# A two-matmul kernel on eight cores: first chunk of x in two loads, the first parts in three groups of products, the second weight in half loads, the last unit in two halves

## What was changed

The first chunk of x is loaded and converted in two pieces: tile 0 (128 columns), then the other three tiles; the first product waits for the first piece alone. Parts 0, 1 and 2 run as three groups of four products (all high-high, then all high-low, then all low-high), each group with its own wait; before, only part 0 ran so, and parts 1 and 2 waited for both halves at their start. The blocks of w2 are loaded in two halves of 512 KB, one step of the stream apart, and behind the load of w of the same step instead of ahead of it. The load of the labels moves from the fifth place to behind the load of part 4. The last output unit is computed, scaled and stored in two halves of 256 columns.

```diff
--- before.py
+++ after.py
@@ -60,6 +60,7 @@
 
     together = PARTS - SPLIT
     RESULTS = 8
+    EARLY = 3
 
 
     x_by = [1, 2, 3, 5, 6, 8, 9, 11, 12, 14, 15, 16]
@@ -81,6 +82,11 @@
     at = y_tops_from + NT
     late = NB - LATE
     piece_at.update({at: ("top", late), at + 1: ("top", late + 1), at + 2: ("inverse", late), at + 3: ("mult", late)})
+    w2_half_at = {A_AT - RAW + n: divmod(n, 2) for n in range(4)}
+    w2_half_at.update({A_AT + 1: (2, 0), A_AT + 2: (2, 1)})
+    for i, (kind, j) in piece_at.items():
+        if kind == "mult" and j + W2_RAW < NB:
+            w2_half_at.update({i: (j + W2_RAW, 0), i + 1: (j + W2_RAW, 1)})
     scaled_at = {piece[1]: i for i, piece in piece_at.items() if piece[0] == "mult"}
 
 
@@ -88,7 +94,9 @@
                   6: [("inverse", late + 2)], 7: [("mult", late + 2)], 8: [("inverse", late + 3)],
                   9: [("mult", late + 3)]}
 
-    out_units = [(q, t) for t in range(NT) for q in range(2)] + [(q, t) for q in range(2, NQ) for t in range(NT)]
+    whole = [(q, t) for t in range(NT) for q in range(2)] + [(q, t) for q in range(2, NQ) for t in range(NT)]
+    out_units = [(q, t, 0, BANK) for q, t in whole[:-1]]
+    out_units += [(*whole[-1], h * BANK // 2, (h + 1) * BANK // 2) for h in range(2)]
 
     with ExitStack() as ctx:
         base = [SCRATCH + 128]
@@ -156,6 +164,8 @@
         w_loaded = [sem(f"w_loaded{n}") for n in range(RAW)]
         w2_loaded = [sem(f"w2_loaded{n}") for n in range(W2_RAW)]
         x_again_loaded = [sem(f"x_again_loaded{t}") for t in range(NT)]
+        x_first_loaded = sem("x_first_loaded")
+        x_first_ready = sem("x_first_ready")
         x_high_ready = sem("x_high_ready")
         x_low_ready = sem("x_low_ready")
         w_high_ready = sem("w_high_ready")
@@ -212,17 +222,18 @@
             def load_x(c):
                 sp.dma_start(x_raw[:, c, :], x_turned[c]).then_inc(x_loaded[c], DMA)
 
-            def load_w2(j):
+            def load_w2(j, h):
                 if j >= W2_RAW:
                     sp.wait_ge(w2_scaled, j - W2_RAW + 1)
-                sp.dma_start(w2_raw[:, j % W2_RAW, :, :, :].rearrange("p g n i -> p (g n i)"), w2[j]
-                             ).then_inc(w2_loaded[j % W2_RAW], DMA)
+                pairs = slice(h * PAIRS // 2, (h + 1) * PAIRS // 2)
+                sp.dma_start(w2_raw[:, j % W2_RAW, pairs, :, :].rearrange("p g n i -> p (g n i)"),
+                             w2[j, :, h * D // 2:(h + 1) * D // 2]).then_inc(w2_loaded[j % W2_RAW], DMA)
 
             load_w(0)
-            load_x(0)
+            sp.dma_start(x_raw[:, 0, 0:P], x_turned[0, :, 0:P]).then_inc(x_first_loaded, DMA)
+            sp.dma_start(x_raw[:, 0, P:T], x_turned[0, :, P:T]).then_inc(x_loaded[0], DMA)
             load_w(1)
             load_x(1)
-            sp.dma_start(labels[:, :], label).then_inc(label_loaded, DMA)
             load_w(2)
             load_x(2)
             for i in range(3, len(x_after)):
@@ -231,23 +242,19 @@
                 for c in x_after[i]:
                     load_x(c)
                 load_w(i)
+                if i == LEAD + 1:
+                    sp.dma_start(labels[:, :], label).then_inc(label_loaded, DMA)
             for i in range(len(x_after) - RAW, STREAM):
-                if i == A_AT - RAW:
-                    load_w2(0)
-                if i == A_AT - 3:
-                    load_w2(1)
                 if i + RAW < STREAM and i + RAW >= len(x_after):
                     load_w(i + RAW)
-                if i == A_AT + 1:
-                    load_w2(2)
-                if piece_at.get(i, ("", 0))[0] == "mult" and piece_at[i][1] + W2_RAW < NB:
-                    load_w2(piece_at[i][1] + W2_RAW)
+                if i in w2_half_at:
+                    load_w2(*w2_half_at[i])
             for t in range(NT):
                 sp.wait_ge(y_done, 3 * NT + t + 1)
                 sp.dma_start(x_again[t][:, :], x[t * P:(t + 1) * P, :]).then_inc(x_again_loaded[t], DMA)
-            for n, (q, t) in enumerate(out_units):
+            for n, (q, t, lo, hi) in enumerate(out_units):
                 sp.wait_ge(result_ready, n + 1)
-                sp.dma_start(out[t * P:(t + 1) * P, q * BANK:(q + 1) * BANK], result[n % RESULTS][:, :]
+                sp.dma_start(out[t * P:(t + 1) * P, q * BANK + lo:q * BANK + hi], result[n % RESULTS][:, lo:hi]
                              ).then_inc(result_stored[n % RESULTS], DMA)
             for n in range(RESULTS):
                 sp.wait_ge(result_stored[n], DMA * len(range(n, len(out_units), RESULTS)))
@@ -290,6 +297,13 @@
                 copy(x_split[:, :, 0, c, :], x_raw[:, c, :].rearrange("p (t n) -> p t n", t=NT), ACT.Copy
                      ).then_inc(x_high_ready, 1)
 
+            def x_first():
+                act.wait_ge(x_first_loaded, DMA)
+                copy(x_split[:, 0, 0, 0, :], x_raw[:, 0, 0:P], ACT.Copy).then_inc(x_first_ready, 1)
+                act.wait_ge(x_loaded[0], DMA)
+                copy(x_split[:, 1:NT, 0, 0, :], x_raw[:, 0, P:T].rearrange("p (t n) -> p t n", t=NT - 1), ACT.Copy
+                     ).then_inc(x_high_ready, 1)
+
             def w_high(i):
                 act.wait_ge(w_loaded[i % RAW], DMA * (i // RAW + 1))
                 if i >= SPLIT:
@@ -320,7 +334,10 @@
                 w_high(i)
                 if i < len(x_after):
                     for c in x_after[i]:
-                        x_high(c)
+                        if c:
+                            x_high(c)
+                        else:
+                            x_first()
                 if i == A_AT:
                     act.wait_ge(a_loaded, DMA)
                     copy(a_halves[:, :, 0, :], a_raw[:, :, :], ACT.Copy).then_inc(a_high_ready, 1)
@@ -351,6 +368,8 @@
             step = Steps(dve, dve_step)
 
             def x_low(c):
+                if c == 0:
+                    dve.wait_ge(x_first_ready, 1)
                 dve.wait_ge(x_high_ready, c + 1)
                 v.tensor_tensor(x_split[:, :, 1, c, :], x_raw[:, c, :].rearrange("p (t n) -> p t n", t=NT),
                                 x_split[:, :, 0, c, :].bitcast(F32), ALU.subtract).then_inc(x_low_ready, 1)
@@ -381,7 +400,7 @@
                 last.then_inc(low_stack_ready, 1)
 
             def w2_top(j):
-                dve.wait_ge(w2_loaded[j % W2_RAW], DMA * (j // W2_RAW + 1))
+                dve.wait_ge(w2_loaded[j % W2_RAW], 2 * DMA * (j // W2_RAW + 1))
                 if j >= 2:
                     dve.wait_ge(w2_top_ready, j - 1)
                 v.tensor_reduce(w2_part[:, j % 2, :], w2_raw[:, j % W2_RAW, :, :, :].rearrange("p g n i -> p n g i"),
@@ -433,17 +452,18 @@
                               banks[2 * (t % 2) + 1][:, :].bitcast(I16)).then_inc(y_late_taken, 1)
 
             def finish(n):
-                q, t = out_units[n]
-                cols = slice(q * BANK, (q + 1) * BANK)
+                q, t, lo, hi = out_units[n]
+                cols = slice(q * BANK + lo, q * BANK + hi)
+                part = result[n % RESULTS][:, lo:hi]
                 dve.wait_ge(o_done, n + 1)
                 if n >= RESULTS:
                     dve.wait_ge(result_stored[n % RESULTS], DMA * (n // RESULTS))
-                v.scalar_tensor_tensor(out=result[n % RESULTS][:, :], in0=out_bank(n)[:, :],
+                v.scalar_tensor_tensor(out=part, in0=out_bank(n)[:, lo:hi],
                                        scalar=y_scale[:, t:t + 1], in1=w2_scale[:, cols], op0=ALU.mult, op1=ALU.mult
                                        ).then_inc(o_taken, 1)
                 dve.wait_ge(o_taken, n + 1)
                 dve.wait_ge(x_again_loaded[t], DMA)
-                v.tensor_tensor(result[n % RESULTS][:, :], result[n % RESULTS][:, :], x_again[t][:, cols], ALU.add
+                v.tensor_tensor(part, part, x_again[t][:, cols], ALU.add
                                 ).then_inc(result_ready, 1)
 
             does = {"top": w2_top, "inverse": w2_inverses, "mult": w2_mult, "y_top": y_top}
@@ -490,18 +510,21 @@
                 mm(bank[:, :], x_split[:, t, 0, c, :], w_split[:, s, 1, :], start=False, stop=False)
                 return mm(bank[:, :], x_split[:, t, 1, c, :], w_split[:, s, 0, :], start=False, stop=False)
 
-            def first_part():
-                s = slice(0, 1)
-                pe.wait_ge(w_high_ready, 1)
-                pe.wait_ge(x_high_ready, 1)
+            def early_part(i):
+                s = i % SPLIT
+                pe.wait_ge(w_high_ready, i + 1)
+                if i == 0:
+                    pe.wait_ge(x_first_ready, 1)
                 for t in range(NT):
-                    mm(y_bank(0, t)[:, :], x_split[:, t, 0, 0, :], w_split[:, 0, 0, :], start=True, stop=False)
-                pe.wait_ge(w_low_ready, 1)
+                    if i or t == 1:
+                        pe.wait_ge(x_high_ready, i + 1)
+                    mm(y_bank(0, t)[:, :], x_split[:, t, 0, i, :], w_split[:, s, 0, :], start=i == 0, stop=False)
```

(14 more changed lines are left out.)

## The program it belongs to

```python
y = x @ weight.T + 0.5 * (x @ lora_A[label]) @ lora_B_w.T        # float32
w_int8, w_scale = quantize_rows(ffn_weight)                       # |max| of each row / 127
y_int8, y_scale = quantize_rows(y)
out = x + (y_int8 @ w_int8.T) * y_scale * w_scale.T
```

## Baseline

| | |
|---|---|
| time, median of 3 runs | 261.96 us (261.64 to 263.09) |
| the profiled execution: its own time / span of its slowest core | 260.79 us / 259.0 us |
| spans of the 8 cores | 256.5 to 259.0 us |
| PE (TensorE matmul) busy | 248.2 us, 96% |
| DVE (VectorE) busy | 186.7 us, 72% |
| ACT (ScalarE) busy | 96.8 us, 37% |
| chain that ended last | PE 92%, DMA 5%, DVE 1%, SPq 1% |
| DMA | 47.64 MB, mean 184 GB/s |

### One profiled run, no edit

One profiled execution on the slowest core, in us unless ns is written; L12 is line 12 of the kernel. 1 busy time (PEld: TensorE's weight loads), 2 busy tenths in 40 slices (PEclk: granted clock), 3 DMA queues, 4 the chain that ended last, 5 costly groups with the idle time before them and its releaser, 6 DMA issues.

```text
span 259.0 us, 2973 instructions; the slowest of 8 cores (256.5 to 259.0 us)
## 1 busy us (share of the span) xinstructions
PE 248.2 (96%) x1138; PEld 181.3 (70%) x1138; DVE 186.7 (72%) x216; ACT 96.8 (37%) x123; POOL 20.8 (8%) x29
## 2 busy tenths in 40 slices
PE   0999999999999999999999999999999999999993
PEld 0788876568888888888888888888886644444441
DVE  2535466978797987997987976897278559997442
ACT  3625442217636245654244275211546302022000
POOL 0510000200100300301101100020000000200000
PEclk9999999999999999999999999999999999999999
DMA  7789999955849859679588488522469622111222
GB/s 157 247 228 252 238 279 314 299 163 182 221 143 287 232 147 266 201 197 274 169 236 240 145 247 226 167 91 68 134 163 302 228 81 84 59 70 74 84 81 81
DMA packets 17518, 47.64 MB, mean 184 GB/s; under 512 B 2080, under 2 KB 2080, under 8 KB 14944
## 3 DMA queue, kind: packets, MB, share of 16 engines
q1 hardware_dynamic: 17424, 47.19, 62.1%
q0 software_dynamic: 80, 0.26, 0.3%
HBM read 43.25 MB, written 4.19 MB: 183 GB/s over the span
## 4 chain that ended last, share of the span: by engine, by line
PE 92%; DMA 5%; DVE 1%; SPq 1%; ACT 0%; issue 0%
PE bank L572 21%; PE bank L489 21%; PE bank L490 21%; PE bank L491 21%; DMA w_raw<-w 3%; PE bank L528 3%; DMA x_raw<-x_turned 2%; PE bank L488 1%; PE bank L558 1%; PE bank L498 1%; PE bank L501 1%; PE bank L504 0%; PE bank L535 0%; SPq L210 0%; DVE result L441 0%; DVE w_split L366 0%
## 5 line engine op out<-in xcount | busy, mean ns | idle before, releaser
L489 PE MATMUL bank<-w_split,x_split 128*128 128x512 f32 x252 | 98.5, 391 | 0.5 <-DVE w_split L366 0.5
L491 PE MATMUL bank<-w_split,x_split 128*128 128x512 f32 x252 | 98.1, 389 | 0.0
L490 PE MATMUL bank<-w_split,x_split 128*128 128x512 f32 x252 | 98.1, 389 | 0.0
L297 ACT ACTIVATE w_split<-w_raw 128x512 fp32r<-128x512 f32 x68 | 43.0, 632 | 98.4 <-PE bank L491 72.7
L366 DVE TENSOR_TENSOR w_split<-w_raw,w_split 128x512 fp32r<-128x512 f32 x64 | 43.8, 684 | 45.6 <-ACT w_split L297 45.4
L572 PE MATMUL bank<-w_ints,y_turned 128*128 128x512 bf16 x256 | 55.7, 379 | 0.0
L489 PEld LDWEIGHTS bank<-w_split,x_split 128*128 128x128 f32 x252 | 47.3, 188 | 12.0 <-DVE w_split L366 1.4
L491 PEld LDWEIGHTS bank<-w_split,x_split 128*128 128x128 f32 x252 | 47.3, 188 | 9.9
L490 PEld LDWEIGHTS bank<-w_split,x_split 128*128 128x128 f32 x252 | 47.3, 188 | 9.7
L572 PEld LDWEIGHTS bank<-w_ints,y_turned 128*128 128x128 bf16 x256 | 24.9, 98 | 29.5
L303 ACT ACTIVATE w_ints<-w_ints 128x2048 bf16<-128x2048 int16 x16 | 30.4, 1902 | 26.9 <-DVE w_ints L403 26.9
(11 more groups left out here) (42 smaller groups left out, 75.9 us busy)
## 6 DMA issues: line engine op xcount, KB each, us to landing
w_raw<-w SPq DMA_DIRECT2D x68, 256.0 KB, 5.1
w_raw<-w SPq DMA_DIRECT2D x16, 1024.0 KB, 7.2
x_raw<-x_turned SPq DMA_DIRECT2D x16, 256.0 KB, 4.8
x_again<-x SPq DMA_DIRECT2D x4, 1024.0 KB, 8.2
out<-result SPq DMA_DIRECT2D x16, 256.0 KB, 2.2
labels<-label SPq DMA_DIRECT2D x1, 0.5 KB, 5.7
a_raw<-lora_a,a_row POOLq DMA_INDIRECT x1, 5.3
```

The lines of the kernel that those rows point to most:

```text
L297: copy(w_split[:, i % SPLIT, 0, :], w_raw[:, i % RAW, :], ACT.Copy).then_inc(w_high_ready, 1)
L489: mm(bank[:, :], x_split[:, t, 0, c, :], w_split[:, s, 0, :], start=c == 0, stop=False)
L490: mm(bank[:, :], x_split[:, t, 0, c, :], w_split[:, s, 1, :], start=False, stop=False)
L491: return mm(bank[:, :], x_split[:, t, 1, c, :], w_split[:, s, 0, :], start=False, stop=False)
```

## A guess before measuring

The prediction took TensorE to bound the kernel, with VectorE's two steps on the last unit and its store ending the chain. 0.8 + 0.4 + 0.75, about 1.95 us off 261.96, gave 260.0 us, stated as 260.1; range 258.9 to 261.8 us.

## On the chip

Change in run time: -0.63%.

The changed kernel takes 260.22 us in the median of 19 runs; the kernel before takes 261.94 us in as many. The ratio is 0.9937 with a 95% interval of 0.9921 to 0.9952: 0.6% faster, 1.7 us. The forecast was 260.1 us.

A forecast was written before the change was run, and what follows sets the result against it.

The forecast's parts named there:

- the start: First chunk of x: product 0 near 4.6 us, other quarters near 5.75 us, one slow product and 0.35 us saved; 0.8 us less.
- the middle: Load of w after the LoRA step: with w first and half loads between, TensorE's stall goes; 0.4 us less.
- the finer waits of parts 1 and 2: Waits per group in parts 1 and 2: they find their data ready and give nothing.
- The end: Behind the last product: VectorE's steps shrink to about 0.4 and 0.35 us, last store carries half the bytes; 0.75 us less.
- the additional weight loads hide: Last unit in halves: extra weight loads, 57 ns each, cost TensorE next to nothing; a half product needs 108 ns.
- The rival of the forecast: First 40 us: smaller descriptors and added issues delay x and w, new stalls of 2 us or more, 262.6 us; slower: 0.06.

## Afterwards

### Why the time came out as forecast, and one step did not

The change made the kernel 1.7 us faster, 0.6%, as forecast. The main cause is shown by adding its parts one after another on one chip at the full clock: the kernel before took 261.50 us; with the second weight in half loads behind w alone it took 260.48 us; with the last output unit in two halves as well 259.36 us; with the change of the start added, the whole change, 260.03 us. Two parts gain, 0.8 to 1.0 and 0.8 to 1.1 us (mean span of all cores, and median time). The third, forecast to gain, does not: it measured 0.4 to 0.7 us more. The sum of the forecast came out by luck: it counted 0.8 us for the start that were not there, and half of what the middle gave.

**The start: forecast 0.8 us less, measured 0.4 to 0.7 us more at the full clock. This step failed.** That the 0.8 us were not gained is shown. The size of the loss is not: its standard error is 0.16 us on the 0.4 us of mean span, and with this change alone, on a chip that granted 0.92 of the clock, the ratio to the kernel before was 0.9990 (0.9946 to 1.0035). The forecast let a quarter load of x land sooner, product 0 start near 4.6 us, the other products at 5.75 us, and the stretch of slow products end sooner.
- Product 0 did start earlier, at 4.83 us in the mean of 24 cores against 5.32 us in 56 cores with one load. But little of that came from the small load: ScalarE converts w until about 4.3 us first, and on 18 of the 24 cores the quarter was converted right behind it. Its conversion started only 0.16 us earlier than that of the whole chunk had (4.39 against 4.55 us); the rest is its length, 0.3 instead of 0.63 us.
- The other three quarters came from a second load, issued 0.47 us later (1.63 against 1.16 us), and their conversion started at 5.37 us, 0.8 us after that of the whole chunk. TensorE stood idle behind product 0 for up to 1.4 us, and the second group of four products started at 7.39 instead of 7.16 us. Product 1 itself started only 0.08 us later (5.96 against 5.88 us). The rest is that the first product after a start or a gap takes longer, 0.56 us to the next one instead of 0.43, and a gap behind the early product 0 makes that happen twice.
- The early product brought no earlier full pace. Products stood 0.43 us apart in the first stretch and 0.23 us after it, the two levels of 1.2 and 2.4 GHz (512 columns take 427 ns at the lower). From the start of the second group to that of part 1 it took 3.08 us with two loads and 3.14 us with one. So the later start of the second group is carried on to part 1: 10.47 against 10.30 us. The Trainium skill ("TensorE: Matmul & The Clock Gate", section "Wait — 56ns, not 53.3ns?") gives starts 426.7 ns apart for 512 columns at the lower level and 215.7 ns at the upper; the trace agrees, with 1.71 us for four and 3.45 us for sixteen bfloat16 products, while the float32 products here stood 227 ns apart.
- Counter-check: with the chunk in one load and still converted in two pieces, the pieces were converted from 4.45 and 4.66 us, part 1 started at 9.78 us, and the kernel took 285.5 us where the one with no change of the start took 286.04 us, on a chip that granted 0.89 of the clock. In the mean span of all cores the two lie 0.39 us apart (standard error 0.14 us). The start of part 1, 0.5 us earlier than in the 56 cores with one load and one conversion (standard error 0.15 us), shows that the shorter first conversion helps and that the second load spoils it. What it is worth in time is not settled: the two kernels also differ in the waits of parts 1 and 2, every run on that chip had half of its cores at a clock of 0.87 and the others at 0.91, and at the full clock this was not tried.
- The later start of part 1, 0.17 us with a standard error of 0.12 us, is about half of the 0.4 us of mean span. On 7 of the 24 cores (18 of the 56 with one load) the slow products went on past it. At the full clock alone the start of part 3, behind all slow products, was 16.24 us (16 cores, two loads) against 15.78 us (24 cores, one load), with standard errors of 0.14 and 0.09 us, the size of the whole loss; over all chips it was 16.06 against 15.89 us. Why the full pace came later in those executions stays open.
- The forecast also held that the finer waits of parts 1 and 2 give nothing. That was so on the slowest core that was read, not on all: without them TensorE waited 0.2 to 1.0 us for x ahead of part 1 or of part 2 on 8 of 48 cores, with them on 1 of 40 (0.4 us). In the mean that is 0.1 us. The groups and the later load of the labels were not run alone.

**The middle: forecast 0.4 us less, measured 0.8 to 1.0 us less. Right mechanism, half the size.** In the kernel before, part 12 of w was issued at 31.24 us right behind a block of 1 MB of the second weight and reached ScalarE after 8.96 us, too late for TensorE. With w ahead and half blocks between, it was converted at 38.0 instead of 40.2 us, and TensorE's idle time from 36 to 46 us, 0.3 to 1.1 us on six of eight cores before, was gone: in all traces together 11 of 24 cores had such a wait with whole blocks, none of 64 with half loads. The size was read from the slowest core alone, and the forecast put its whole idle time here; it had 0.4 us there and 0.5 us in all, while four others had 0.6 to 1.1 us there. The mean over the eight cores, 0.5 us, still leaves 0.3 us of the 0.8 us of mean span that no wait in the trace shows; the profiled execution of before (260.79 us) was 1.1 us under its median, so its stalls may have been shorter than usual, which is not shown.

The Trainium skill ("DMA: Bandwidth & Descriptors", section "Queues, rings and completion order") says that each of the DMA engines consumes the descriptors of one queue in ring order; by that rule a load behind a big block waits for it, and the trace agrees, with the 8.96 us above. No kernel had the order or the halving alone, but the loads point to the order: all 11 waits stood ahead of part 12, whose load took 8.69 us to land behind the whole block and 5.67 us ahead of the half blocks, while the load of part 13, behind one half block instead of a whole one, took 8.26 us where it had taken 9.00.

The gain in time was seen at the full clock only. On a chip that granted 0.92 of it the half loads gave nothing that could be told from noise, though the interval also holds the 0.4% of the full clock (ratio 0.9988, 0.9950 to 1.0026); on one that granted 0.89 the half loads and the last unit together gave 0.7 us, what the last unit gives alone. That TensorE asks for w more slowly there is the likely reason, not a shown one.

**The end: forecast 0.75 us less, measured 0.8 us less.** From VectorE's first step behind the last product to the end of the span 4.11 us became 3.31 us in the mean of the cores. VectorE's two steps went from 0.76 and 0.69 us to 0.49 and 0.42 us, 0.54 us less where the forecast had 0.70 (0.4 and 0.35; so they shrink by less than half), and the stretch of the store, 128 instead of 256 KB, gave 0.26 us where the sum left 0.05. Here too a term that was too high and one that was too low came out near the sum. That the additional weight loads hide was right: the last 14 units took 48.40 instead of 48.36 us. With this change alone that time was 3.33 us as well.

**The rival of the forecast,** new stalls in the first 40 us from smaller descriptors, did not appear: in the changed kernel one core of eight waited once from 15 us on, 0.4 us, and in the kernel before three did up to 36 us, 0.2 to 0.3 us each. What the second load was seen to delay lies in part 0 itself.

### What to carry to other kernels

Cutting the first load of a chain helps only if all the work behind the first piece can proceed: look at when the last piece lands, and at what the converting engine is doing when the first one does. Here one load with the conversion cut in two gave the early start without a late remainder. Cut the last unit of work when its post-processing and store run behind the last matmul; put a load that the bottleneck waits for ahead of the big ones of the same queue, and size that gain by the stall on all cores, not on the slowest one.

### What was not expected of the hardware

- The stretch of slow products ends at very different times. In the changed kernel one core ran its second group of four in 1.40 us (from 8.06 us), while another still ran four in 1.71 us from 9.21 us. The recorded granted clock reads 1.00 for this stretch of the kernel before (5 to 11 us), although its products stand 0.43 us apart; the spacing shows the level there, the clock row does not.
- A load of 256 KB issued right behind one of 512 KB took nearly as long to land as one right behind 1 MB: 8.26 us (part 13 of the changed kernel) against 8.69 us (part 12 of the kernel before) in the mean of eight cores, with other loads of the queue in flight. One issued ahead of every block of the second weight took 5.67 us.
- With whole blocks of the second weight the idle time near 41 us was on 5 of 16 cores at 0.92 of the clock, and on 6 of 8 at 1.00. Three executions are too few to say that the clock makes the difference.
